# Eight-core sequence model: a second buffer for the weights' high halves, first-layer halves in the first stage, and chunk products one step later in the recurrence

## The chip, the cores and the metric

The kernel runs on all 8 cores of one Trainium2 chip. Each core computes one batch row and none exchanges data with another. The time is the device time in microseconds (us) of the slowest core. The engines are TensorE (PE), VectorE (DVE), ScalarE (ACT), GpSimd (POOL) and SyncE (SP), which issues the DMAs.

## The reference

One row has 512 tokens of 128 features. Four blocks follow one another, each `x = layernorm(x + block(x))`:

```python
p = fsmn_memory(x @ W1 + bias1);  block1 = p @ W2 + bias2        # 40 taps over time

for i in range(6):                                               # block 2
    q, k, v = split(shift_tokens(x) @ Wqkv[i])                   # 16 heads of 64
    q, k = rotary(l2norm(q) * q_scale[i]), rotary(l2norm(k) * k_scale[i])
    x = local_attention(q, k, v, window=32) @ Wo[i] + x
    x = ffn(shift_tokens(x)) + x

for i in range(2):                                               # block 3: a gated recurrence
    ni, fi = tanh(h_in @ Wi[i].T), h_in @ Wif[i].T
    for t in range(512):
        g = sigmoid(h @ Whf[i].T + bhf[i] + fi[t]);  h = h + g * (tanh(ni[t]) - h)
# then a gate over the result, and block 4: a mixture of 8 experts, 2 per token
```

## The kernel before

**Stages.** `stage_fsmn` computes block 1 in feature-major form (128 features on the partitions, 512 tokens in a row). `stage_layers` does the six layers in 24 items: item i is unit u = i mod 4 (128 tokens) of layer l = i div 4. `stage_recurrence` does block 3, the gate and the experts. Each stage is a block of instruction streams, one per engine, ordered by hand, with semaphores between them. All five engines leave a stage before the next begins.

**High and low halves.** The product with Wqkv is made in a reduced 32-bit format (F32R) from two halves. ACT copies a weight block of 128x512 into its high half (`split_hi`, L838 to L840), DVE subtracts that from the block for the low half (`split_lo`, L1036 to L1038), and PE adds three products (high x high, high x low, low x high) in L564. There are six such blocks per layer (0, 1 for q, 2, 3 for k, 4, 5 for v), one buffer `wqkv[HI]` and one `wqkv[LO]`, and a raw buffer `wraw` which DMAs fill. For the activations DVE casts (L1059) and subtracts (L1062) in the same way; the tile is `xs`. Since the high buffer is single, ACT's copy for the next layer waits until PE has used the block for the last item of the layer.

**The pipeline of items.** The streams of `stage_layers` run over steps s; in each, a function is called with a lag, and works on item s − lag. An item takes: projection (L564), rotation of q and k by a table that POOL makes (L1078, L1084 on DVE, the sum L962 and the scaling L971 on POOL), transposes on PE (L594) and copies of them on ACT (L800, L809), scores (L628 to L643), their maximum (L1116 on DVE), exponentials (L821), the product with v (L662), the output projection (L676), then the feed-forward net. POOL multiplies `table` by the layer's `scale` into `tab` (L934). `next_weights` places the halves of the next layer by pairs of blocks in the last item of a layer:

```python
if item(s, lag) is not None and (s - lag) % UNITS == UNITS - 1:
    for j in blocks:
        if s - lag < ITEMS - 1 or j < NQK:
            split_hi((s - lag) // UNITS + 1, j)
```

On ACT the pair (2, 3) stands with lag 2 ahead of `copy_o` and the exponentials, (4, 5) with lag 2 in the middle of a step and (0, 1) with lag 1 at its end. That makes steps 4l + 5, 4l + 5 and 4l + 4 of ACT's stream.

**The start of the second stage.** ACT makes all six high halves of layer 0 (L840). DVE makes xs, a memset, `centring` (L1207), waits for the DMA of `lru_vec`, makes `bias` (L1211), `gain` and the first columns of `tn`, then six low halves. POOL clears `vmix` and `vtok` (L1003, L1004). SP issues scale, the layer's other weights, then `lru_w` and `lru_vec` (L534, L535).

**The recurrence.** The two recurrent layers run step by step, the second LAG = CH + 5 = 21 steps behind the first, in chunks of CH = 16 steps. The state is held as a part and a value; a step is a scan on DVE (L1834), two scalings of Whf by the state on DVE (L1788), four column tiles of products on PE (L1481), and the sigmoid on ACT (L1694). Of the first layer's outputs DVE sums `h` at the last step of a chunk (L1843, AT_H = 15). From it PE makes the second layer's input product `ni` (AT_INPUT), the forget product (AT_FORGET), the bias product (AT_BIAS) and the product with the unscaled part (AT_HIDDEN), ACT makes the tanh (L1698) and the tanh of it (L1702), and DVE makes the difference of neighbouring columns, called change (L1798). The AT_ numbers say at which step of the chunk each stands; between two such products stand the products of both layers' steps.

## Time and profile before

| | us |
|---|---|
| median of 3 runs | 990.47 (988.07 to 1034.06) |
| the profiled execution: its time | 988.32 |
| the profiled execution: its span, core 5 (the slowest) | 986.5 |
| spans of the other cores | 977.2 to 985.9 |
| first stage | 0 to 40.75 |
| layers: start and fill of the pipeline | 40.75 to 115.6 |
| layers: the full pipeline, and its end | 115.6 to 549.1, to 588.3 |
| recurrence: both layers | 588.3 to 926.8 |
| gate and experts | 926.8 to 986.5 |

The span runs from the first to the last instruction of a core; the time has 1.8 us more. A row of a timeline gives start, length, engine, line, operation, the output and inputs by the program's names, and the number of instructions (x2: a run of two, whose length is that of both); in brackets stands how long the engine was idle before it, and what ended this. L with a number is a line of the kernel. PEclk is the granted clock of TensorE, 1.00 being full.

### The profile page before, as it was taken

What the parts mean: (1) busy time and instruction counts of PE and PEld (TensorE: products, weight loads), DVE (VectorE), ACT (ScalarE), POOL (GpSimd) and SP (SyncE); (2) the same over time, 40 slices, a digit from 0 to 9 for tenths busy, and PEclk for the clock granted to TensorE, in tenths of its full rate; (3) what the DMA queues carried; (4) which work ended last, traced back from release to release, by engine and by line L of the source; (5) the groups of instructions that cost most, each with busy time, mean ns of one, the idle gap of its engine ahead of it and who ended that gap; (6) DMA issues with size and microseconds to landing.
All of it is one profiled execution on the core that took longest, in us unless ns stands there. A gap on an engine that the chain in (4) does not pass through costs nothing. (4 is left out here: it accounts for less than half of the span.)

```text
span 986.5 us, 37604 instructions; the slowest of 8 cores (977.2 to 986.5 us)
## 1 busy us (share of the span) xinstructions
PE 834.7 (85%) x14714; PEld 665.2 (67%) x14714; DVE 842.7 (85%) x3314; ACT 661.3 (67%) x2474; POOL 476.6 (48%) x480
## 2 busy tenths in 40 slices
PE   6467999999999999999999877788788777777686
PEld 2235778878787787887878765666666666666453
DVE  7376889899899889989989538999999999999675
ACT  1125889998999898999999834554554555555333
POOL 0269979989998998998998310000000000000102
PEclk9658999999999999999999975555555555555689
DMA  4112020211202201021020000000000000000000
GB/s 117 49 43 75 13 63 13 86 47 29 76 12 73 71 19 63 13 87 46 24 77 13 12 17 16 5 4 4 5 4 4 4 5 4 5 5 4 1 1 11
DMA packets 16544, 30.07 MB, mean 30 GB/s; under 512 B 4056, under 2 KB 7408, under 8 KB 16368
## 3 DMA queue, kind: packets, MB, share of 16 engines
q1 hardware_dynamic: 16368, 27.68, 9.6%
q8 instruction: 116, 1.90, 0.8%
q14 instruction: 60, 0.49, 0.2%
HBM read 21.12 MB, written 0.26 MB: 22 GB/s over the span
## 5 line engine op out<-in xcount | busy, mean ns | idle before, releaser
L1788 DVE TENSOR_SCALAR sb_rec_scaled_w<-sb_keep_lru_w,sb_rec_state 128x128 f32<-128x128 f32 x1024 | 246.4, 281 | 1.6
L821 ACT ACTIVATE sb_lay_prob<-ps_lay_bankS,sb_lay_nmax,sb_lay_rn 128x128 f32<-128x128 f32 x384 | 172.0, 478 | 5.8 <-DVE sb_lay_nmax L1127 5.4
L564 PE MATMUL ps_lay_bankA<-sb_keep_wqkv,sb_lay_xs 128*128 128x512 f32 x432 | 142.4, 442 | 25.1 <-DVE sb_keep_wqkv L1038 13.7
L954 POOL TENSOR_TENSOR sb_lay_rn<-sb_lay_floor,sb_keep_power 128x8 f32<-128x8 f32 x96 | 160.8, 1675 | 4.2
L1834 DVE TENSOR_TENSOR_SCAN sb_rec_state<-sb_rec_factor,sb_rec_state 128x2 f32<-128x2 f32 x1024 | 143.5, 160 | 13.7 <-ACT sb_rec_factor L1694 5.7
L962 POOL TENSOR_TENSOR sb_lay_rot<-sb_lay_rot,sb_lay_rotb 128x512 f32<-128x512 f32 x96 | 124.1, 1303 | 0.4 <-DVE sb_lay_rotb L1084 0.4
L564 PEld LDWEIGHTS ps_lay_bankA<-sb_keep_wqkv,sb_lay_xs 128*128 128x128 f32 x432 | 74.3, 199 | 39.0 <-issue 13.9
L1481 PE MATMUL ps_keep_a0even<-sb_rec_factor,sb_rec_scaled_w 128*32 128x1 f32 x2040 | 72.9, 202 | 28.9 <-ACT sb_rec_factor L1694 6.9
L1481 PE MATMUL ps_keep_a0odd<-sb_rec_factor,sb_rec_scaled_w 128*32 128x1 f32 x2048 | 73.2, 202 | 26.1 <-DVE sb_rec_scaled_w L1788 4.8
L1694 ACT ACTIVATE sb_rec_factor<-ps_keep_a0even 128x1 f32<-128x1 f32 x256 | 44.2, 173 | 75.1 <-PE ps_keep_a0even L1481 74.8
L1694 ACT ACTIVATE sb_rec_factor<-ps_keep_a0odd 128x1 f32<-128x1 f32 x256 | 44.2, 173 | 71.1 <-PE ps_keep_a0odd L1481 71.0
L1481 PEld LDWEIGHTS ps_keep_a0even<-sb_rec_factor,sb_rec_scaled_w 128*32 128x32 f32 x2040 | 52.0, 142 | 51.8 <-DVE sb_rec_scaled_w L1788 30.7
L821 ACT ACTIVATION_READ_ACCUMULATOR sb_lay_prob<-ps_lay_bankS,sb_lay_nmax,sb_lay_rn 128x1 f32 x384 | 86.4, 225 | 0.0
L1764 POOL TENSOR_TENSOR sb_rec_base<-sb_keep_x,sb_keep_xn 128x256 f32<-128x256 f32 x2 | 1.7, 844 | 175.0 <-DVE sb_rec_state L1834 175.0
L1481 PEld LDWEIGHTS ps_keep_a0odd<-sb_rec_factor,sb_rec_scaled_w 128*32 128x32 f32 x2048 | 52.2, 142 | 48.5 <-DVE sb_rec_scaled_w L1788 33.1
L176 POOL TENSOR_TENSOR sb_rec_in_rstd<-sb_rec_in_var,sb_keep_power 128x1 f32<-128x1 f32 x4 | 2.2, 546 | 160.0 <-DVE sb_rec_in_var L172 160.0
L1481 PE MATMUL ps_rec_a1odd<-sb_rec_factor,sb_rec_scaled_w 128*32 128x1 f32 x2048 | 72.4, 200 | 4.7 <-ACT sb_rec_factor L1694 4.4
L1078 DVE TENSOR_TENSOR sb_lay_rot<-ps_lay_bankA,sb_lay_tab 128x512 f32<-128x512 f32 x96 | 65.3, 681 | 11.8 <-ACT sb_lay_sq L785 10.7
L785 ACT ACTIVATE sb_lay_sq<-ps_lay_bankA 128x512 f32<-128x512 f32 x96 | 60.5, 632 | 22.0 <-PE ps_lay_bankA L564 21.9
L1481 PE MATMUL ps_rec_a1even<-sb_rec_factor,sb_rec_scaled_w 128*32 128x1 f32 x2040 | 72.3, 201 | 0.8 <-ACT sb_rec_factor L1694 0.5
L1084 DVE TENSOR_TENSOR sb_lay_rotb<-ps_lay_bankA,sb_lay_tab 128x256 f32<-128x256 f32 x192 | 71.2, 411 | 0.6 <-POOL sb_lay_rot L962 0.6
L1116 DVE TENSOR_REDUCE sb_lay_smax<-ps_lay_bankS 128x8 f32<-128x1024 f32 x48 | 58.3, 1215 | 8.9 <-PE ps_lay_bankS L643 7.6
(351 smaller groups left out, 2199.4 us busy)
## 6 DMA issues: line engine op xcount, KB each, us to landing
sb_keep_wraw<-att_wqkv SPq DMA_DIRECT2D x36, 256.0 KB, 4.5
sb_lay_vmix<-sb_lay_vtok SPq DMA_DIRECT2D x48, 128.0 KB, 2.3
sb_lay_wo<-att_wo SPq DMA_DIRECT2D x6, 512.0 KB, 3.8
sb_lay_w<-ffn_w SPq DMA_DIRECT2D x6, 384.0 KB, 4.2
sb_keep_wraw<-moe_w SPq DMA_DIRECT2D x6, 256.0 KB, 4.1
sb_lay_w<-ffn_w SPq DMA_DIRECT2D x6, 192.0 KB, 4.1
sb_lay_scale<-att_scale SPq DMA_DIRECT2D x6, 128.0 KB, 4.4
sb_keep_lru_w<-lru_w SPq DMA_DIRECT2D x1, 576.0 KB, 6.9
```

The source lines that it names most:

```text
L564: last = pe.matmul(bank[:, :], xs[a][:, i % 2, :], wqkv[c][:, j, :], start=(n == 0), stop=(n == 2))
L785: act.activation(sq[:, j % 2, :], bankA[j % 2][:, :], ACT.Square).then_inc(sq_done, 1)
L821: last = act.activation(prob[:, place, :], bankS[:, q % 2, k * P:(k + 1) * P], ACT.Exp, bias=nmax[:, place:place + 1], scale=rn[:, i % 2, ...
L954: pool.tensor_tensor(rn[:, i % 2, j, :], floor[:, i % 2, j, :], keep["power"][:, 0:1].broadcast_to([P, HB]), ALU.pow).then_inc(rn_done, 1)
L962: pool.tensor_tensor(rot[:, i % 2, j, :], rot[:, i % 2, j, :], rotb[:, j % 2, :], ALU.add).then_inc(added, 1)
L1078: dve.tensor_tensor(rot[:, i % 2, j, :].rearrange("p (h e) -> p h e", e=DH), part, cos, ALU.mult).then_inc(rot_cos, 1)
L1084: last = dve.tensor_tensor(rotb[:, j % 2, :].rearrange("p (h e) -> p h e", e=DH)[:, :, a:a + H2], part[:, :, c:c + H2], sin, ALU.mult)
L1116: dve.tensor_reduce(smax[:, g * 2 * HQ:(g + 1) * 2 * HQ], bankS[:, :, :].rearrange("p b (h e) -> p (b h) e", e=P), AX.X, ALU.max, negate=T ...
L1481: last = pe.matmul(out[m:m + COLS, :], weights[:, m:m + COLS], src, start=start, stop=stop, skip_group_check=True)
L1694: act.activation(factor[n][:, 1, t:t + 1], column(n, t), ACT.Sigmoid, scale=-1.0).then_inc(kept_scaled[n], 1)
L1788: dve.tensor_scalar(scaled_w[n][:, t % 2, :], w[:, W_HF[n], :], v[n][:, t:t + 1], None, ALU.mult).then_inc(kept_scaled[n], 1)
L1834: dve.tensor_tensor_scan(state[n][:, BEFORE:TO, t + 1], factor[n][:, :, t], state[n][:, V:TO + 1, t], 0.0, ALU.mult, ALU.add).then_inc(v_d ...
```

## The change

Three parts.

**Start.** The six high halves of layer 0 are made by ACT in the first stage, right after its projection copy, and the six low halves by DVE there, between the sum of the taps and the convolution's result. `centring`, `bias`, `gain` and `tn` are made by DVE between the centring and the variance of the first stage's norm. POOL's memsets of `vmix` and `vtok`, and SP's DMAs of `lru_w`, `lru_vec` and the first `scale` go there too.

**Layers.** A second high buffer `whi1` is added, and layers alternate between the two; the low buffer stays single. ACT's copies are placed in items of their own: pair (0, 1) in step 4l + 2, (2, 3) in step 4l + 4, (4, 5) in step 4l + 5. DVE's low splits stay in place and take over the wait for the last use. SP issues the weights of layer l + 2 in the last item of a layer (before: those of l + 1 in the second). To make room, `tab` becomes single: its part for unit u is rewritten once the item before with the same u is rotated; and `b3rest` uses `xn`.

**Recurrence.** LAG is CH + 6; the bias product comes first (step 0), then input (1), forget (2), and hidden (4); the tanhs stand at 2 and 3; the change at 4, between the scans and the scalings.

```diff
@@ stage_fsmn: SP, ACT, POOL
+            sp.dma_start(keep["lru_w"][:, :, :], ins["lru_w"]).then_inc(keep["lru_in"], 16)
+            sp.dma_start(keep["lru_vec"][:, :], ins["lru_vec"]).then_inc(keep["lru_in"], 16)
+            sp.dma_start(keep["scale"][:, 0, :], ins["att_scale"][0:1, :].broadcast_to([P, 4 * DH])).then_inc(keep["scale_in"], 16)
...
+            for j, loaded in enumerate(keep["w_in"]):
+                act.wait_ge(loaded, 16)
+                act.activation(keep["wqkv"][0][:, j, :], keep["wraw"][:, j, :], ACT.Copy).then_inc(keep["w_hi"], 1)
...
+            pool.memset(keep["vmix"][:, :, :], 0.0)
+            pool.memset(keep["vtok"][:, SEQ // P - 1, :], 0.0)
@@ stage_fsmn: DVE
+            for j in range(len(keep["w_in"])):
+                dve.wait_ge(keep["w_hi"], j + 1)
+                dve.tensor_tensor(keep["wqkv"][1][:, j, :], keep["wraw"][:, j, :], keep["wqkv"][0][:, j, :].bitcast(F32),
+                                  ALU.subtract).then_inc(keep["w_lo"], 1)
...
             ln.dve_centre(dve, 1, y[:, :])
+            dve.wait_ge(keep["made"], 1)
+            dve.tensor_tensor(keep["centring"][:, :], keep["ident"][:, :], keep["mean"][:, :], ALU.subtract)
+            dve.wait_ge(keep["lru_in"], 32)
+            lru_vec = keep["lru_vec"]
+            for n in range(2):
+                dve.tensor_scalar(keep["bias"][:, n, :], keep["ident"][:, :], lru_vec[:, 1 + n:2 + n], None, ALU.mult)
+            dve.tensor_scalar(keep["gain"][:, :], lru_vec[:, 0:1], 1.0, None, ALU.add)
+            for n in range(2):
+                dve.tensor_copy(keep["tn"][:, n, 0:1], lru_vec[:, 4 + n:5 + n])
             ln.dve_floor(dve, 1, ALU.add, 1e-5)
@@ stage_layers
-        wqkv = keep["wqkv"]
+        whi = [keep["wqkv"][0], f.sb("whi1", [P, 3 * INNER // BANK, BANK], F32R)]
+        wlo = keep["wqkv"][1]
...
-                if u == 1:
-                    qkv_weights(l + 1)
                 if u == UNITS - 1 and l + 1 < DEPTH:
                     late_weights(l + 1)
+                    qkv_weights(l + 2)
@@ stage_layers: ACT
-                if l:
-                    act.wait_ge(qk_ps if j < NQK else v_ps, l * UNITS * NQK - NQK + j + 1 if j < NQK else l * UNITS * NV - NV + j - NQK + 1)
-                act.activation(wqkv[HI][:, j, :], wraw[:, j, :], ACT.Copy).then_inc(w_hi, 1)
+                if l > 1:
+                    act.wait_ge(v_ps, (l - 1) * UNITS * NV)
+                act.activation(whi[l % 2][:, j, :], wraw[:, j, :], ACT.Copy).then_inc(w_hi, 1)
...
-                if item(s, lag) is not None and (s - lag) % UNITS == UNITS - 1:
+                if item(s, lag) is not None and (s - lag) % UNITS == blocks[0] // 2 + 1:
...
-                need(pool, rot_sin, (i - 2 * UNITS + 1) * NQK)
+                need(pool, rot_sin, (i - UNITS + 1) * NQK)
@@ stage_layers: DVE
                 dve.wait_ge(w_hi, l * NBLK + j + 1)
+                if l:
+                    dve.wait_ge(qk_ps if j < NQK else v_ps, l * UNITS * NQK - NQK + j + 1 if j < NQK else l * UNITS * NV - NV + j - NQK + 1)
@@ stage_recurrence
-    LAG = CH + 5
+    LAG = CH + 6
...
-    AT_INPUT, AT_FORGET, AT_BIAS, AT_HIDDEN = 0, 1, 2, 3
-    AT_TANH, AT_TANH_TANH, AT_CHANGE, AT_H = 1, 2, 3, CH - 1
+    AT_BIAS, AT_INPUT, AT_FORGET, AT_HIDDEN = 0, 1, 2, 4
+    AT_TANH, AT_TANH_TANH, AT_CHANGE, AT_H = 2, 3, 4, CH - 1
```

The order of instructions at three places. First DVE at the end of stage 1 and the start of stage 2, before (`fsmn` names are stage 1, `lay` stage 2):

```order
L340 SCALAR_TENSOR_TENSOR sb_fsmn_y<-ps_fsmn_conv,sb_fsmn_bias,sb_fsmn_xf 128x512
L86 TENSOR_TENSOR sb_fsmn_ln_yc<-sb_fsmn_y,ps_fsmn_ln_bank 128x512
L100 TENSOR_SCALAR sb_fsmn_ln_var<-ps_fsmn_ln_bank 128x4
...
L1059 CAST sb_lay_xs<-sb_keep_x 64x128 x2
L1062 TENSOR_TENSOR sb_lay_xs<-sb_keep_x,sb_lay_xs 64x128 x2
L1206 MEMSET sb_lay_xa 128x1
L1207 TENSOR_TENSOR sb_keep_centring<-sb_keep_ident,sb_keep_mean 128x128
L1211 TENSOR_SCALAR sb_keep_bias<-sb_keep_ident,sb_keep_lru_vec 128x128 x2
L1212 TENSOR_SCALAR sb_keep_gain<-sb_keep_lru_vec 128x1
L1214 COPY sb_keep_tn<-sb_keep_lru_vec 128x1 x2
L1038 TENSOR_TENSOR sb_keep_wqkv<-sb_keep_wraw,sb_keep_wqkv 128x512 x6
L1078 TENSOR_TENSOR sb_lay_rot<-ps_lay_bankA,sb_lay_tab 128x512
```

and after:

```order
L349 TENSOR_TENSOR sb_keep_wqkv<-sb_keep_wraw,sb_keep_wqkv 128x512 x6
L352 SCALAR_TENSOR_TENSOR sb_fsmn_y<-ps_fsmn_conv,sb_fsmn_bias,sb_fsmn_xf 128x512
L86 TENSOR_TENSOR sb_fsmn_ln_yc<-sb_fsmn_y,ps_fsmn_ln_bank 128x512
L356 TENSOR_TENSOR sb_keep_centring<-sb_keep_ident,sb_keep_mean 128x128
L360 TENSOR_SCALAR sb_keep_bias<-sb_keep_ident,sb_keep_lru_vec 128x128 x2
L361 TENSOR_SCALAR sb_keep_gain<-sb_keep_lru_vec 128x1
L363 COPY sb_keep_tn<-sb_keep_lru_vec 128x1 x2
L100 TENSOR_SCALAR sb_fsmn_ln_var<-ps_fsmn_ln_bank 128x4
...
L1076 TENSOR_TENSOR sb_lay_xs<-sb_keep_x,sb_lay_xs 64x128 x2
L1220 MEMSET sb_lay_xa 128x1
L1092 TENSOR_TENSOR sb_lay_rot<-ps_lay_bankA,sb_lay_tab 128x512
```

Everything between the difference of xs and the first rotation, but for one memset, now stands in stage 1.

Second, ACT in the layers, in the last item of a layer, before (`gl` is the gelu of the feed-forward net, `oT` the attention's output, `prob` the exponentials):

```order
L875 ACTIVATE sb_lay_gl<-ps_lay_bankW,sb_lay_vec 128x128
L785 ACTIVATE sb_lay_sq<-ps_lay_bankA 128x512
L875 ACTIVATE sb_lay_gl<-ps_lay_bankW,sb_lay_vec 128x128 x2
L840 ACTIVATE sb_keep_wqkv<-sb_keep_wraw 128x512 x2
L832 ACTIVATE sb_lay_oT<-ps_lay_bankO 128x512
L821 ACT_TABLE_LOAD
L821 ACTIVATE sb_lay_prob,sb_lay_psum<-ps_lay_bankS,sb_lay_nmax,sb_lay_rn 128x128 x4
```

and after, one step of ACT's stream earlier:

```order
L892 ACTIVATE sb_lay_gl<-ps_lay_bankW,sb_lay_vec 128x128
L802 ACTIVATE sb_lay_sq<-ps_lay_bankA 128x512
L892 ACTIVATE sb_lay_gl<-ps_lay_bankW,sb_lay_vec 128x128 x2
L857 ACTIVATE sb_keep_wqkv<-sb_keep_wraw 128x512 x2
L849 ACTIVATE sb_lay_oT<-ps_lay_bankO 128x512
L838 ACT_TABLE_LOAD
L838 ACTIVATE sb_lay_prob,sb_lay_psum<-ps_lay_bankS,sb_lay_nmax,sb_lay_rn 128x128 x4
```

The pair (2, 3) keeps its neighbours, but belongs to step 4l + 4 instead of 4l + 5. The pair (0, 1), two blocks in a place like it later in the step, leaves step 4l + 4.

Third, PE in the recurrence, steps 0 to 3 of a chunk before; `a0` and `a1` are the gates of the first and second layer, `ni` the second layer's input product:

```order
L1481 MATMUL ps_rec_ni<-sb_rec_h,sb_keep_lru_w 32x16 x4
L1481 MATMUL ps_keep_a0even<-sb_rec_factor,sb_rec_scaled_w 32x1 x4
L1481 MATMUL ps_rec_a1odd<-sb_rec_factor,sb_rec_scaled_w 32x1 x4
L1481 MATMUL ps_rec_a1even<-sb_rec_h,sb_keep_lru_w 32x16 x4
L1481 MATMUL ps_keep_a0even<-sb_rec_factor,sb_rec_scaled_w 32x1 x4
L1481 MATMUL ps_rec_a1odd<-sb_rec_factor,sb_rec_scaled_w 32x1 x4
L1481 MATMUL ps_rec_a1even<-sb_keep_ones,sb_keep_bias 32x16 x4
L1481 MATMUL ps_keep_a0even<-sb_rec_factor,sb_rec_scaled_w 32x1 x4
L1481 MATMUL ps_rec_a1odd<-sb_rec_factor,sb_rec_scaled_w 32x1 x4
L1481 MATMUL ps_rec_a1even<-sb_keep_tn,sb_keep_lru_w 32x16 x4
```

and after:

```order
L1485 MATMUL ps_rec_a1even<-sb_keep_ones,sb_keep_bias 32x16 x4
L1485 MATMUL ps_keep_a0even<-sb_rec_factor,sb_rec_scaled_w 32x1 x4
L1485 MATMUL ps_rec_a1odd<-sb_rec_factor,sb_rec_scaled_w 32x1 x4
L1485 MATMUL ps_rec_ni<-sb_rec_h,sb_keep_lru_w 32x16 x4
L1485 MATMUL ps_keep_a0even<-sb_rec_factor,sb_rec_scaled_w 32x1 x4
L1485 MATMUL ps_rec_a1odd<-sb_rec_factor,sb_rec_scaled_w 32x1 x4
L1485 MATMUL ps_rec_a1even<-sb_rec_h,sb_keep_lru_w 32x16 x4
```

The product that reads `h` first, ni, stands a step's products of both layers later than before. On DVE the change (L1798 before, L1802 after) moves from the end of step 3 to between the scans and the scalings of step 4:

```order
L1834 SCALAR_TENSOR_TENSOR sb_rec_state<-sb_rec_factor,sb_rec_state 128x2 x2
L1788 TENSOR_SCALAR sb_rec_scaled_w<-sb_keep_lru_w,sb_rec_state 128x128 x2
L1798 TENSOR_TENSOR sb_rec_state<-sb_keep_tn 128x16
L1834 SCALAR_TENSOR_TENSOR sb_rec_state<-sb_rec_factor,sb_rec_state 128x2 x2
L1788 TENSOR_SCALAR sb_rec_scaled_w<-sb_keep_lru_w,sb_rec_state 128x128 x2
```

and after:

```order
L1838 SCALAR_TENSOR_TENSOR sb_rec_state<-sb_rec_factor,sb_rec_state 128x2 x2
L1792 TENSOR_SCALAR sb_rec_scaled_w<-sb_keep_lru_w,sb_rec_state 128x128 x2
L1838 SCALAR_TENSOR_TENSOR sb_rec_state<-sb_rec_factor,sb_rec_state 128x2 x2
L1802 TENSOR_TENSOR sb_rec_state<-sb_keep_tn 128x16
L1792 TENSOR_SCALAR sb_rec_scaled_w<-sb_keep_lru_w,sb_rec_state 128x128 x2
```

The scalings of that step now stand behind the change.

## Rows read from the trace of the kernel before

**Rows 1.** Windows: stretch, length, busy of PE, PEld, DVE, ACT, POOL; PEclk; DMA.
```profile
53.40:115.60 62.20, 48.28 (x351) 34.04 (x352) 46.32 (x95) 33.18 (x99) 54.80 (x62) 0.80 0.14 39
115.60:549.10 433.50, 416.81 (x4564) 345.32 (x4564) 394.94 (x888) 399.82 (x1145) 392.65 (x378) 1.00 0.16 47
```

**Rows 2.** Timeline of DVE, 27 to 36.5 us: start, length, engine, line, operation.
```profile
30.18 0.75 DVE L340 SCALAR_TENSOR_TENSOR sb_fsmn_y<-ps_fsmn_conv,sb_fsmn_bias,sb_fsmn_xf 128x512 f32<-128x512 f32 x1 [4.38 <-PE ps_fsmn_conv L288]
...
35.46 0.16 DVE L100 TENSOR_SCALAR sb_fsmn_ln_var<-ps_fsmn_ln_bank 128x4 f32<-128x4 f32 x1 [2.62 <-PE ps_fsmn_ln_bank L95]
```

**Rows 3.** Timeline of all engines, 40.7 to 57 us.
```profile
41.12 2.62 DVE L1059 CAST sb_lay_xs<-sb_keep_x 64x128 fp32r<-64x128 f32 x2 [0.65 <-DVEq L221]
...
43.78 0.60 DVE L1062 TENSOR_TENSOR sb_lay_xs<-sb_keep_x,sb_lay_xs 64x128 fp32r<-64x128 f32 x2
...
47.48 1.40 POOL L934 TENSOR_TENSOR sb_lay_tab<-sb_keep_table,sb_lay_scale 128x256 f32<-128x256 f32 x2 [3.82 <-DMA sb_lay_scale<-att_scale]
...
51.99 0.48 DVE L1211 TENSOR_SCALAR sb_keep_bias<-sb_keep_ident,sb_keep_lru_vec 128x128 f32<-128x128 f32 x2 [7.17 <-DMA sb_keep_lru_vec<-lru_vec]
...
52.57 3.69 DVE L1038 TENSOR_TENSOR sb_keep_wqkv<-sb_keep_wraw,sb_keep_wqkv 128x512 fp32r<-128x512 f32 x6
...
53.40 2.90 PE L564 MATMUL ps_lay_bankA<-sb_keep_wqkv,sb_lay_xs 128*128 128x512 f32 x6 [13.66 <-DVE sb_keep_wqkv L1038]
55.06 0.60 ACT L785 ACTIVATE sb_lay_sq<-ps_lay_bankA 128x512 f32<-128x512 f32 x1 [10.53 <-PE ps_lay_bankA L564]
56.19 0.68 DVE L1078 TENSOR_TENSOR sb_lay_rot<-ps_lay_bankA,sb_lay_tab 128x512 f32<-128x512 f32 x1
```

**Rows 4.** Windows of two items, from maximum to maximum: the second has the layer's end.
```profile
179.60:199.60 20.00, 19.81 (x227) 16.67 (x228) 17.75 (x41) 19.11 (x55) 18.15 (x19) 1.00 0.16 51
199.60:222.50 22.90, 20.64 (x227) 16.66 (x228) 21.71 (x47) 20.56 (x58) 19.69 (x19) 1.00 0.20 59
```

**Rows 5.** Timeline of PE at the end of a layer, and in an ordinary item.
```profile
213.00 1.95 PE L676 MATMUL ps_lay_bankW<-sb_lay_oT,sb_lay_wo 128*128 128x128 f32 x16
215.19 0.63 PE L594 MATMUL ps_keep_a0odd<-sb_keep_ident,sb_lay_rot 128*128 128x128 f32 x4 [0.24 <-ACT sb_lay_qT L800]
...
217.38 0.96 PE L564 MATMUL ps_lay_bankA<-sb_keep_wqkv,sb_lay_xs 128*128 128x512 f32 x3 [1.07 <-DVE sb_lay_xs L1062]
...
275.40 1.95 PE L676 MATMUL ps_lay_bankW<-sb_lay_oT,sb_lay_wo 128*128 128x128 f32 x16
277.18 0.60 PE L594 MATMUL ps_keep_a0even<-sb_keep_ident,sb_lay_rot 128*128 128x128 f32 x4
```

**Rows 6.** Timeline of ACT, DVE and POOL at the end of the layer.
```profile
209.71 1.17 ACT L840 ACTIVATE sb_keep_wqkv<-sb_keep_wraw 128x512 fp32r<-128x512 f32 x2
...
212.65 2.45 DVE L1038 TENSOR_TENSOR sb_keep_wqkv<-sb_keep_wraw,sb_keep_wqkv 128x512 fp32r<-128x512 f32 x2
...
212.84 1.72 POOL L962 TENSOR_TENSOR sb_lay_rot<-sb_lay_rot,sb_lay_rotb 128x512 f32<-128x512 f32 x1
```

**Rows 7.** Timeline of DVE in the recurrence, one chunk and the steps around it.
```profile
713.11 0.17 DVE L1843 TENSOR_TENSOR sb_rec_h<-sb_rec_state,sb_keep_tn 128x16 f32<-128x16 f32 x1
713.19 0.23 DVE L1834 TENSOR_TENSOR_SCAN sb_rec_state<-sb_rec_factor,sb_rec_state 128x2 f32<-128x2 f32 x2
...
714.00 0.26 DVE L1834 TENSOR_TENSOR_SCAN sb_rec_state<-sb_rec_factor,sb_rec_state 128x2 f32<-128x2 f32 x2
...
717.70 0.28 DVE L1834 TENSOR_TENSOR_SCAN sb_rec_state<-sb_rec_factor,sb_rec_state 128x2 f32<-128x2 f32 x2
...
723.00 0.17 DVE L1843 TENSOR_TENSOR sb_rec_h<-sb_rec_state,sb_keep_tn 128x16 f32<-128x16 f32 x1
...
725.76 0.35 DVE L1834 TENSOR_TENSOR_SCAN sb_rec_state<-sb_rec_factor,sb_rec_state 128x2 f32<-128x2 f32 x2
...
726.42 0.28 DVE L1834 TENSOR_TENSOR_SCAN sb_rec_state<-sb_rec_factor,sb_rec_state 128x2 f32<-128x2 f32 x2
```

**Rows 8.** Waits of PE, 600 to 926 us: what for, us in total, times, longest.
```profile
PE ps_rec_ni L1481 <- DVE sb_rec_h L1843: 11.1, 28, 0.6
```

75 lines of the change are left out of this document (31 added, 44 removed).

## The prediction

> **What bounds the kernel now.** I read the windows by stage first, then the timeline where a stage changes its bound, then the waits. Of the 986.5 us of the span, 433.5 are the full pipeline of the layers, where TensorE (PE) is busy for 416.8, VectorE (DVE) for 394.9, ACT for 399.8 and POOL for 392.7: PE bounds it, and the other three are close behind [rows 1]. In the 62.2 us in which that pipeline fills, POOL is busy for 54.8 and PE for 48.3, so the fill goes at POOL's pace [rows 1]. Ahead of the fill stands a hole: PE waits 13.66 us for its first projection [rows 3]. At the end of a layer an item takes 22.9 us where the one before took 20.0 [rows 4]. The recurrence is a chain of scan, scaling, product and sigmoid, one step after another, and its waits name one spot: PE waits 28 times for `sb_rec_h`, 11.1 us in all [rows 8].
>
> **Part 1, the start.** The hole is a queue on DVE. The casts of xs end at 43.74 instead of in half a microsecond, the difference ends at 44.38, then DVE stands 7.17 us for the DMA of lru_vec until 51.99, computes four small things, and makes the six low halves in 3.69 us from 52.57; PE starts at 53.40 and the first rotation at 56.19, as DVE finishes its last half [rows 3]. All of this goes to the first stage. There DVE idles 4.38 us before the convolution's result and 2.62 before the variance [rows 2]; the six splits (3.69) fit into the first with 0.7 to spare, and the small ones (0.6 from 51.99 to 52.57 [rows 3], and the centring of a 128x128 tile, by my estimate 1 us together) into the second with 1.5 to spare. ACT has nothing in the program there between its projection copy and the square of the norm, so its six copies (0.59 each by the pair at 209.71 [rows 6], 3.5 us) are free. The DMA of lru_vec follows the weights on SP's queue, so that it can't hold the second stage any more. Price in stage 1: nothing. If the low halves came 0.7 us late the excess would push the result of the stage by that much; I take 0 and keep +1.
>
> In the second stage the first xs needs casts and difference. The difference, two operations over the same tiles, takes 0.60; left alone the two casts take no longer, by my estimate, and xs is ready at 41.12 + 0.60 + 0.60 = 42.3. In the trace the casts took 2.62 [rows 3], while POOL cleared vmix and vtok (L1003, L1004). These memsets go to stage 1, but the products of the table, 1.40 for two [rows 3], come there in their place, since their scale now lands early. If each cast waits for one of them, xs is ready at 42.3 + 1.4 = 43.7; I take one and a bit, 43.1. From there on nothing is ahead of PE: ACT's square came 55.06 − 53.40 = 1.66 after PE's start and took 0.60 [rows 3], so the rotation starts at 43.1 + 1.66 + 0.60 + 0.05 = 45.4 instead of 56.19, a gain of 10.8 (ends: 10.2 and 11.6). Since the fill is POOL's, and POOL's chain hangs on the rotation, all of it moves as a block, and I carry the 10.8 through whole.
>
> The Trainium skill (SBUF — State Buffer, section "Who interferes with whom") says that DVE and GpSimd share one pair of SBUF ports, which an instruction in a two-port mode, as casts can be, holds to its end. The stretched casts agree with it. By the rule taken strictly, both casts and the difference (it reads two SBUF tiles) each wait for a table product, and the rotation starts at 46.7, a gain of 9.5.
>
> **Part 2, the layers.** The second high buffer allows ACT's copies before the last item of a layer has used the old ones. What does it release? At the boundary DVE is busy for 21.71 of 22.9 us, PE only for 20.64 [rows 4], and the waits there are for DVE: PE waits 1.07 at 217.38 for the difference of xs [rows 5], which is late because the two low halves at 212.65 took 2.45 us (0.61 each at the start [rows 3]), stretched by POOL's sum at 212.84 [rows 6]. The splits stay where they were in DVE's order, all six of them, at 0.61 or more each: 3.7 us of additional DVE work at a boundary which is 2.9 longer. ACT's copy at 209.71 had been done for 1.8 us when DVE took it up. So an earlier high half buys nothing: gain 0 (ends: 0, and the full 2.9 × 5 = 14.5 if the splits then meet no POOL work and find gaps).
>
> It has a price. The pair (2, 3) stands first in ACT's step, ahead of the output copy and four exponentials, and is moved from the boundary step to the ordinary step before. What it does to PE is seen by comparing the same place with and without it: from the start of the output projection (L676) to the next transposes (L594) 215.19 − 213.00 = 2.19 us with the pair, 277.18 − 275.40 = 1.78 without [rows 5]. PE in an ordinary item has no slack (19.81 of 20.00 busy [rows 4]), so the 0.41 is lost: 0.41 × 5 = 2.1. In the boundary step it is returned only if DVE doesn't bound there. The pair (0, 1) moves to a place two steps earlier, late in ACT's step, where the following copies have slack; 0. The waits added on the low splits (for the last projection with the old half) stood on ACT before, and are met by the time DVE gets there; 0. DMAs: the next weights are now issued once per layer, a layer ahead, behind the copies of vmix; nobody waits for them for 60 us. The single table is rewritten item by item after its last rotation, four items of 20 us ahead: 0.
>
> The Trainium skill (TensorE: Matmul & The Clock Gate, section "Architectural detail: the array is 16× 32×32, not 1× 128×128") says that ACT takes its instructions strictly in order. By this alone, all that stands behind the pair would be 1.17 us late, and five ordinary items would lose 5.9 us instead of 2.1; the rows show that PE feels 0.41 of it.
>
> **Part 3, the recurrence.** A chunk of 16 steps takes 723.00 − 713.11 = 9.89 from h to h [rows 7]. Scan to scan, step 0 takes 714.00 − 713.19 = 0.81 and step 4 726.42 − 725.76 = 0.66; the h sum pushes the chain by 713.19 − 713.11 = 0.08 as it stands on DVE between a scaling and a scan, and the change of the same 16 columns does the same at the end of step 3 [rows 7]. From 714.00 to 717.70 are six steps, with the change's 0.08 and step 4's 0.07 in them: (3.70 − 0.15) / 6 = 0.59 for a plain one. So 16 plain steps would be 9.44, step 0 is 0.22 over and step 4 0.07, and 0.16 are the two small operations. After the change PE has at step 0 the product with the bias, which waits for nothing, and takes up h one step later, long done. So the 0.22 goes. The change of layer 2's input goes into step 4 behind the scans and in front of the scalings; with LAG one step longer it is needed at step 5, and the 0.07 goes too, I take it. The 0.16 of the two small operations stay. Gain 0.29 × 30 full chunks = 8.7, with the first and last chunks 9.0. Against it one more step in all, 0.59. Net 8.4. Ends: 6.2 if the 0.07 stays (32 × 0.07 = 2.2), 11.0 if the change hides wholly in the time between a scan and its scaling (32 × 0.08 = 2.6).
>
> **The sum.** 10.8 + 8.4 − 2.1 = 17.1 against the profiled execution: its span 986.5, its time 988.3, so 971.2. The median of the three runs shown lies 2.2 above the profiled one and the fastest at 988.07, so I add a little: 971.5.
>
> **Rivals.** (A) The boundaries lose their excess as well. For it: the full 2.9 us are there to be taken, ACT is busy for 20.56 of the 22.9 [rows 4], and high halves that are ready early take a dependency from DVE, which is why its splits met POOL at 212.65 and not elsewhere. Against: DVE, not ACT, is at its limit there. Two thirds of 14.5 and no 2.1: 971.5 − 9.7 − 2.1 = 959.7.
> (B) The fill doesn't carry the gain. POOL starts with table products whenever DVE's new work lets it and PE's first products come at a lower clock (0.80 granted over the fill [rows 1]); if half of the 10.8 is lost until the pipeline is full, 971.5 + 5.4 = 976.9. Against it: POOL is busy for 54.8 of the 62.2 us, whatever comes before.
> (C) Slower: the change in step 4 has both scalings queued behind it on DVE, and waits for the double tanh, which ACT makes at step 3, a step later than before. If this value comes after the scans of step 4, both layers' scalings, then their products and sigmoids stand. It decides once the double tanh ends later than the scans of step 4; at worst a step per chunk, 32 × 0.59 = 18.9, while the 8.4 of part 3 is gone: 971.5 + 8.4 + 18.9 = 998.8. Against it: ACT has from its place in step 3 to the scans of step 4 most of a step of 0.59 for one operation on 16 columns.
> (D) The change doesn't do what it says in the recurrence: PE still waits, for the product after h is only pushed from step 0 to step 1 and opens with the same weights to load. Then only the start counts, less 2.1 and the extra step: 971.5 + 9.0 = 980.5.
>
> **How the numbers follow.** Mine 0.66, own range 966 to 976 (start 10.2 to 11.6, recurrence 6.2 to 11.0, layers from −2.1 to 0 and some of A's side); A 0.13, B 0.10, C 0.03, D 0.08. 8 in 10 lie between 962 and 979. A change of over 2% is what a measurement of this kernel tells from none: 988.3 × 0.98 = 968.5 for the profiled execution, 970.7 for the median. That lies within my own range: about 0.3 of my case is faster than that, nearly all of A, none of the others: 0.33. Slower by over 2% would be above 1008: less than C's worst, 0.01. The rest, 0.66, lies within 2%.
>
> **What would show it.** Right: PE's first projection near 43.2 and the first rotation near 45.4; the wait of PE for `sb_rec_h` gone from the list and a chunk of 9.60 from h to h; boundary items at 22 to 23 us as before, ordinary items before them longer by 0.4. Wrong: a boundary near 20; a chunk still at 9.8, or DVE waiting for the tanh of ACT in the recurrence; an idle DVE before L100 in stage 1 that ends with a DMA; a fill that takes more than 62 us.

## The result and the profile after

| | us |
|---|---|
| before, median | 988.43 (988.07 to 990.47) |
| after, median | 975.58 (974.08 to 976.33) |
| ratio | 0.9863, 95% interval 0.9839 to 0.9886 |
| profiled execution after: span of the slowest core (core 1) | 974.4 (before 986.5) |

Some executions of a kernel fall into a slower state of the chip (before: one of four, at 1034.06 us); the medians and ratios from here on leave them out. The change gains 1.4%. The forecast was 971.5 us, a gain of 17; the medians lie 12.9 apart, the spans of the slowest cores in the two profiled executions 12.1, and the mean spans of the eight cores 14.7. The measured time lies in the range, 0.4 from its upper end, and the forecast is too good by 4. It is a change of under 2%, which was given 0.66. Where the gain lies, stretch by stretch, as the mean of the eight cores of the profiled executions (an item runs from maximum to maximum, as in [rows 4]; between the third maximum and the last are 21 items):

| stretch | before | after | gain | forecast |
|---|---|---|---|---|
| first cast of xs to first rotation | 15.1 | 4.4 | 10.7 | 10.8 |
| first rotation to third maximum (the fill) | 59.6 | 60.1 | −0.5 | 0 |
| the 21 items | 429.8 | 434.1 | −4.3 | −2.1 |
| recurrence, first scan to last | 336.7 | 328.6 | 8.1 | 8.4 |
| all else | 141.4 | 140.6 | 0.8 | 0 |

The places where the three parts were expected to show are read next, on the slowest core.

DVE at the end of the first stage, after (compare [rows 2]), and the start of the second (compare [rows 3]):

```profile
26.12 3.69 DVE L349 TENSOR_TENSOR sb_keep_wqkv<-sb_keep_wraw,sb_keep_wqkv 128x512 fp32r<-128x512 f32 x6
30.83 0.75 DVE L352 SCALAR_TENSOR_TENSOR sb_fsmn_y<-ps_fsmn_conv,sb_fsmn_bias,sb_fsmn_xf 128x512 f32<-128x512 f32 x1 [1.01 <-PE ps_fsmn_conv L291]
...
35.98 0.16 DVE L100 TENSOR_SCALAR sb_fsmn_ln_var<-ps_fsmn_ln_bank 128x4 f32<-128x4 f32 x1 [1.72 <-PE ps_fsmn_ln_bank L95]
```

```profile
41.32 0.93 DVE L1073 CAST sb_lay_xs<-sb_keep_x 64x128 fp32r<-64x128 f32 x2 [0.32 <-PEq L221]
41.44 1.40 POOL L948 TENSOR_TENSOR sb_lay_tab<-sb_keep_table,sb_keep_scale 128x256 f32<-128x256 f32 x2
...
42.29 1.03 DVE L1076 TENSOR_TENSOR sb_lay_xs<-sb_keep_x,sb_lay_xs 64x128 fp32r<-64x128 f32 x2
...
43.37 2.93 PE L581 MATMUL ps_lay_bankA<-sb_keep_wqkv,sb_lay_xs 128*128 128x512 f32 x6 [3.10 <-DVE sb_lay_xs L1076]
...
45.05 0.60 ACT L802 ACTIVATE sb_lay_sq<-ps_lay_bankA 128x512 f32<-128x512 f32 x1 [3.13 <-PE ps_lay_bankA L581]
45.76 0.69 DVE L1092 TENSOR_TENSOR sb_lay_rot<-ps_lay_bankA,sb_lay_tab 128x512 f32<-128x512 f32 x1 [2.32 <-ACT sb_lay_sq L802]
```

In stage 1 both idle gaps of DVE are shorter (1.01 and 1.72 instead of 4.38 and 2.62) and still end with PE, so what was moved there costs nothing. In stage 2 the first rotation comes 45.76 − 41.32 = 4.44 us after the start of the casts; before it was 56.19 − 41.12 = 15.07. The gain is 10.6 on these two cores. Before, the eight cores took from 13.0 to 16.6; after, all take 4.4.

The waits of PE in the recurrence after, which had the wait for `sb_rec_h` at their head before [rows 8]:

```profile
PE ps_keep_a0even L1485 <- ACT sb_rec_factor L1698: 6.5, 28, 0.3
PE ps_rec_a1odd L1485 <- ACT sb_rec_factor L1698: 4.6, 16, 0.3
```

It is gone. The rows of DVE in a chunk after, to set beside [rows 7]:

```profile
706.64 0.17 DVE L1851 TENSOR_TENSOR sb_rec_h<-sb_rec_state,sb_keep_tn 128x16 f32<-128x16 f32 x1
706.73 0.23 DVE L1838 TENSOR_TENSOR_SCAN sb_rec_state<-sb_rec_factor,sb_rec_state 128x2 f32<-128x2 f32 x2
...
707.32 0.28 DVE L1838 TENSOR_TENSOR_SCAN sb_rec_state<-sb_rec_factor,sb_rec_state 128x2 f32<-128x2 f32 x2
...
709.09 0.28 DVE L1838 TENSOR_TENSOR_SCAN sb_rec_state<-sb_rec_factor,sb_rec_state 128x2 f32<-128x2 f32 x2
...
709.29 0.17 DVE L1802 TENSOR_TENSOR sb_rec_state<-sb_keep_tn 128x16 f32<-128x16 f32 x1
...
709.76 0.29 DVE L1838 TENSOR_TENSOR_SCAN sb_rec_state<-sb_rec_factor,sb_rec_state 128x2 f32<-128x2 f32 x2
...
716.26 0.17 DVE L1851 TENSOR_TENSOR sb_rec_h<-sb_rec_state,sb_keep_tn 128x16 f32<-128x16 f32 x1
```

Step 0 takes 707.32 − 706.73 = 0.59, a plain step. Step 4 takes 709.76 − 709.09 = 0.67 with the change inside it; before, step 3 had the change and step 4 another 0.07. A chunk from h to h takes 9.62 instead of 9.89.

The layers hold the surprise. By "boundary" is meant the item at a layer's end; there are five. The windows of three items of one layer after (from maximum to maximum; the columns are those of [rows 4]), the third of them a boundary, and of another boundary:

```profile
150.64:170.18 19.54, 18.97 (x206) 15.67 (x205) 17.20 (x43) 18.35 (x54) 18.66 (x20) 1.00 0.06 15
170.18:190.73 20.55, 20.16 (x227) 16.71 (x228) 17.82 (x41) 19.14 (x55) 18.65 (x19) 1.00 0.07 15
190.73:213.56 22.83, 20.33 (x227) 16.54 (x227) 21.68 (x46) 19.35 (x55) 19.14 (x19) 1.00 0.18 52
...
273.55:297.98 24.43, 21.92 (x227) 17.42 (x227) 21.70 (x46) 19.46 (x55) 19.58 (x20) 0.93 0.25 79
```

The item ahead of the boundary takes 20.55 (before 20.0 [rows 4]). ACT's busy time in the boundary item fell by one pair, 20.56 to 19.35, and the boundary is as long as it was, with DVE at 21.68. The last row has a lower mean clock, 0.93, and 1.6 us more. All 21 items, to set beside the second row of [rows 1]:

```profile
106.30:545.60 439.30, 419.62 (x4563) 346.69 (x4564) 394.42 (x888) 397.21 (x1143) 392.92 (x378) 0.99 0.16 46
```

On the slowest core the full pipeline is 5.8 us slower (439.3 against 433.5), on the mean of the eight 4.3. Five items ahead of a boundary or of the last item take 0.55 more each, 2.8 together. The five boundaries take 3.9 more: three are at 24.4 and two at 22.8, where before one was at 24.4, three were at 22.8 and one at 22.0. The other items give back 0.9. PE's timeline at a boundary after, to set beside [rows 5]:

```profile
183.54 1.95 PE L693 MATMUL ps_lay_bankW<-sb_lay_oT,sb_lay_wo 128*128 128x128 f32 x16
185.70 0.63 PE L611 MATMUL ps_keep_a0even<-sb_keep_ident,sb_lay_rot 128*128 128x128 f32 x4 [0.21 <-ACT sb_lay_qT L817]
...
208.47 0.97 PE L581 MATMUL ps_lay_bankA<-sb_keep_wqkv,sb_lay_xs 128*128 128x512 f32 x3 [1.58 <-DVE sb_lay_xs L1076]
210.20 0.49 PE L701 MATMUL ps_lay_bankW<-sb_lay_xs,sb_keep_mean 128*128 128x128 f32 x2 [0.75 <-DVE sb_lay_xs L1166]
```

The first two rows are the ordinary item, which now has the pair: 2.16 from L693 to L611, where [rows 5] had 1.78 without it and 2.19 with it. That is 0.38 of the 0.55 which the item is longer; where the rest arises is not shown. The third row is the boundary: PE arrives half a microsecond earlier and waits 1.58 instead of 1.07 for the same xs. What ACT gives back there, DVE keeps. DVE's rows just ahead of these two waits:

```profile
207.32 0.46 DVE L1073 CAST sb_lay_xs<-sb_keep_x 64x128 fp32r<-64x128 f32 x2
207.81 0.60 DVE L1076 TENSOR_TENSOR sb_lay_xs<-sb_keep_x,sb_lay_xs 64x128 fp32r<-64x128 f32 x2
...
208.77 1.37 DVE L1166 COPY sb_lay_xs<-sb_lay_xa 64x128 f32<-64x128 f32 x2
```

### The profile page after: what moved, and what is told of

It reads as the page before. It is cut to its first block and busy times, and to the rows that moved or that the text cites. A ratio compares the mean times of both kernels' runs of the same rounds, so it can differ in the third digit from the quotient of the medians.

```text
span 974.4 us, 37633 instructions; the slowest of 8 cores (961.9 to 974.4 us)
## 1 busy us (share of the span) xinstructions
PE 844.6 (87%) x14714; PEld 674.8 (69%) x14714; DVE 836.3 (86%) x3314; ACT 665.2 (68%) x2474; POOL 476.7 (49%) x480
## 3 DMA queue, kind: packets, MB, share of 16 engines
q1 hardware_dynamic: 16368, 27.68, 10.2%
## 5 line engine op out<-in xcount | busy, mean ns | idle before, releaser
L581 PE MATMUL ps_lay_bankA<-sb_keep_wqkv,sb_lay_xs 128*128 128x512 f32 x288 | 101.6, 439 | 12.6 <-DVE sb_lay_xs L1076 6.3
L1698 ACT ACTIVATE sb_rec_factor<-ps_keep_a0odd 128x1 f32<-128x1 f32 x256 | 43.8, 171 | 62.2 <-PE ps_keep_a0odd L1485 58.3
L1092 DVE TENSOR_TENSOR sb_lay_rot<-ps_lay_bankA,sb_lay_tab 128x512 f32<-128x512 f32 x96 | 65.4, 682 | 20.2 <-ACT sb_lay_sq L802 12.8
L802 ACT ACTIVATE sb_lay_sq<-ps_lay_bankA 128x512 f32<-128x512 f32 x96 | 60.1, 628 | 17.7 <-PE ps_lay_bankA L581 17.5
L581 PE MATMUL ps_lay_bankA<-sb_lay_whi,sb_lay_xs 128*128 128x512 f32 x144 | 63.6, 443 | 4.8 <-DVE sb_lay_xs L1076 4.8
```

Of the source, the lines that this page charges most:

```text
L581: last = pe.matmul(bank[:, :], xs[a][:, i % 2, :], c[:, j, :], start=(n == 0), stop=(n == 2))
L802: act.activation(sq[:, j % 2, :], bankA[j % 2][:, :], ACT.Square).then_inc(sq_done, 1)
L1092: dve.tensor_tensor(rot[:, i % 2, j, :].rearrange("p (h e) -> p h e", e=DH), part, cos, ALU.mult).then_inc(rot_cos, 1)
L1698: act.activation(factor[n][:, 1, t:t + 1], column(n, t), ACT.Sigmoid, scale=-1.0).then_inc(kept_scaled[n], 1)
```

## The experiments

Nine kernels. The first three take back or move one part of the changed kernel, the fourth adds a second low buffer to it, and the fifth moves one part of the changed kernel again. The other four start from the fourth. In the expectations T1, T2 and T3 are rival theories. "Late" is a place behind `centred_square` in ACT's step, the "head" the place ahead of `copy_o` and the exponentials.

### One high buffer again

```diff
-        whi = [keep["wqkv"][0], f.sb("whi1", [P, 3 * INNER // BANK, BANK], F32R)]
+        whi = [keep["wqkv"][0], keep["wqkv"][0]]
...
-                if item(s, lag) is not None and (s - lag) % UNITS == blocks[0] // 2 + 1:
+                if item(s, lag) is not None and (s - lag) % UNITS == UNITS - 1:
```

(and `split_hi` has its old wait for the last use again; the single table and the new places of the DMAs stay)

> The changed kernel with the second high buffer taken out again: one buffer, ACT's three pairs back at their old steps; start and recurrence as changed. Theory T1 (the layers part of the change only costs: the pair (2, 3) in an ordinary item makes it 20.56 instead of 19.97 us, five times, 3.0 us, and PE's longer wait of 1.58 us at the boundary brings more stretches of lower clock there): 970 to 973 us, items ahead of the boundary back at 19.97, PE's wait at the boundary back at 1.1. Rival T2 (the second buffer is neutral or gains, the 4 us missing from the forecast lie in the start or the recurrence): 975 to 979.

Measured: 967.88, ratio to before 0.9791 (0.9773 to 0.9809): 7.7 us faster than the changed kernel, and faster than T1 had it. Its windows ahead of a boundary and over it, and over the 21 items:

```profile
166.38:186.36 19.98, 19.53 (x225) 16.68 (x228) 17.82 (x42) 19.09 (x55) 18.14 (x19) 1.00 0.07 16
186.36:209.21 22.85, 20.33 (x225) 16.59 (x228) 21.68 (x45) 20.44 (x58) 19.61 (x19) 1.00 0.19 55
```

```profile
105.00:536.90 431.90, 410.11 (x4521) 345.04 (x4564) 394.25 (x888) 398.33 (x1145) 393.13 (x378) 1.00 0.17 47
```

Items ahead of a boundary are back at 19.98, and the 21 items of the slowest core take 431.9 instead of 439.3, nearly the whole 7.7. On the mean of the eight cores they take 430.4 instead of 434.1, 3.7 less. The slowest core pays twice that, since it has three boundaries at 24.4 and two at 22.8 in the changed kernel, and one and two here. So the second high buffer, with the places of the copies that come with it, costs 7.7 us of the time, and the rest of the change alone gains 2.1% (interval 1.9 to 2.3).

### The old recurrence

The recurrence's part is taken back, the rest is as changed:

```diff
-    LAG = CH + 6
+    LAG = CH + 5
...
-    AT_BIAS, AT_INPUT, AT_FORGET, AT_HIDDEN = 0, 1, 2, 4
-    AT_TANH, AT_TANH_TANH, AT_CHANGE, AT_H = 2, 3, 4, CH - 1
+    AT_INPUT, AT_FORGET, AT_BIAS, AT_HIDDEN = 0, 1, 2, 3
+    AT_TANH, AT_TANH_TANH, AT_CHANGE, AT_H = 1, 2, 3, CH - 1
```

(and the code of the steps in its old order)

> The changed kernel with the recurrence as it was before (LAG 21, input product at step 0, change at step 3). T1 (the recurrence's gain is the wait for h, 0.22 a step 0, and 0.07 a step 4, less one step): chunk 9.89 instead of 9.62, 975.6 + 8.0 = 983.6, range 982 to 986. T2 (part of the gain of the recurrence is given back elsewhere, so that it is worth less than its rows say): 978 to 981.

Measured: 983.5, ratio 0.9952 (0.9929 to 0.9975). T1 holds: 7.9 us are lost, and by the rows they are (9.89 − 9.62) × 31 − 0.6 = 7.8. On the mean of the eight cores the recurrence, first scan to last, takes 336.9 instead of 328.6.

### The pair late

```diff
                 gelu(s, 2, 5)
-                next_weights(s, (2, 3), 2)
                 copy_o(s, 1, 4)
...
                 next_weights(s, (0, 1), 1)
+                next_weights(s, (2, 3), 1)
                 copy_p(s, 1, 3)
```

> The changed kernel with only ACT's copies of blocks 2 and 3 moved: from the head of step 4l + 4, ahead of the exponentials, to the late place of the step before, where (0, 1) stands in its own step. T1 (it is the place that costs, not the copies): items ahead of the boundary 19.97 instead of 20.56, five times 0.6: 972 to 974, boundary as it is. T2 (ACT's load costs wherever it stands): 975 to 977, with the 0.6 in another item.

Measured: 968.00, ratio 0.9789 (0.9772 to 0.9807), the time of the kernel with one high buffer, and faster than T1 had it. The item with the pair and the one ahead of the boundary:

```profile
147.80:167.34 19.54, 18.98 (x206) 15.68 (x205) 17.18 (x43) 19.27 (x56) 18.65 (x20) 1.00 0.07 15
167.34:187.29 19.95, 19.78 (x227) 16.67 (x228) 17.80 (x41) 18.38 (x54) 18.13 (x19) 1.00 0.07 16
```

ACT is busy for 19.27 of the first and it takes 19.54 as without the pair. It is the place that costs, as T1 says; two copies behind `centred_square` cost nothing. The kernel also gained 4.7 us more than the 2.9 that the items account for (20.55 − 19.97, five times), which the counts below take up.

### A second low buffer

```diff
-        wlo = keep["wqkv"][1]
+        wlo = [keep["wqkv"][1], f.sb("wlo1", [P, 3 * INNER // BANK, BANK], F32R)]
...
-            def next_weights(s, blocks, lag):
-                if item(s, lag) is not None and (s - lag) % UNITS == UNITS - 1:
+            def next_weights(s, part):
+                l, k = divmod(s - 2, UNITS)
+                j = 2 * k + part
+                if s >= 2 and k < 3 and (l + 1 < DEPTH or (l + 1 == DEPTH and j < NQK)):
+                    split_lo(l + 1, j)
```

(on DVE; part 0 is called after `ended`, part 1 where the pairs (0, 1) and (4, 5) stood. ACT's three pairs all stand at the late place, so beside the kernel above, the pair (4, 5) has moved too.)

> The changed kernel with a second low buffer too: DVE makes one low half at each of two places in three items instead of six in the boundary item; ACT's three pairs stand at the late place of three items. T1 (the boundary's 2 to 4.4 us over an ordinary item are DVE's six low halves, met by POOL): boundaries at 20 to 20.6, other items up to 0.3 longer, 958 to 966 us. T2 (DVE has no room in ordinary items: 1.23 more on 17.8 of 19.8 busy, with POOL beside it, is paid there in full): items 20.5 to 21, 970 to 976. T3 (the boundary is long for another reason, such as the weights' arrival): 22 as before and 973 to 978.

Measured: 958.56, ratio 0.9699 (0.9678 to 0.9720), 9.4 less than with the pair late. Its windows, the third being the boundary item:

```profile
146.71:166.50 19.79, 19.26 (x206) 15.65 (x205) 17.58 (x43) 19.39 (x56) 18.86 (x18) 1.00 0.07 15
166.50:186.72 20.22, 20.05 (x227) 16.63 (x228) 18.63 (x43) 19.24 (x55) 19.49 (x19) 1.00 0.07 15
186.72:206.95 20.23, 20.07 (x227) 16.63 (x228) 18.65 (x43) 18.20 (x53) 19.51 (x19) 1.00 0.10 23
```

Boundaries take 20.2 on all cores, 40 of 40, with PE busy for 20.07 of them, and no lower clock. T1 holds: DVE's six low halves in one item made the boundary, and spread over three items they cost 0.25 in each of the two ordinary ones (19.54 and 19.97 without them).

### Where the stretches of lower clock come

In every kernel with DVE's six splits in the boundary item, a boundary takes 22.0, 22.8 or 24.4 us (24.2 to 25.4). At 22.8 PE has a second wait, the 0.75 for L1166 above; at 24.4 it has that wait and then a stretch of 3.4 us (once 6.8) at half the clock, the lower of its two levels, which begins 18.9 to 20.3 us into the item. One such stretch in the changed kernel, and what PE did before it:

```profile
126.53:129.95 3.42, 3.42 (x21) 2.00 (x19) 2.07 (x6) 1.48 (x4) 2.93 (x4) 0.50 0.87 301
123.00:126.50 3.50, 1.65 (x7) 1.13 (x8) 3.28 (x10) 2.16 (x6) 2.53 (x2) 1.00 0.41 80
```

In the 3.50 us before the clock fell, which hold most of the two waits, PE was busy for 1.65. Whether there is a second wait is settled between DVE and POOL, within a few nanoseconds. Here are a boundary with it (core 1) and one without (core 0) of the changed kernel:

```profile
208.77 1.37 DVE L1166 COPY sb_lay_xs<-sb_lay_xa 64x128 f32<-64x128 f32 x2
209.01 1.04 POOL L985 TENSOR_TENSOR sb_lay_rot<-sb_lay_rot,sb_lay_rn 128x512 f32<-128x512 f32 x1
```

```profile
205.06 0.47 DVE L1166 COPY sb_lay_xs<-sb_lay_xa 64x128 f32<-64x128 f32 x2
205.30 1.13 POOL L985 TENSOR_TENSOR sb_lay_rot<-sb_lay_rot,sb_lay_rn 128x512 f32<-128x512 f32 x1
```

POOL's scaling of q or k begins 0.24 to 0.25 us after the first of DVE's two copies, just when the second is due. In the first case the second copy ends only after POOL's operation, in the second POOL takes 0.09 longer and DVE loses nothing. All 240 boundaries of the six kernels with six splits in one item (the five of the table and the one tried after it) are like one or the other, to within 0.01: 112 have the copies at 1.37 and POOL at 1.04, 128 the copies at 0.47 and POOL at 1.13. Counted over the five boundaries of eight cores in one profile each:

| kernel | second wait, of 40 | of these with lower clock |
|---|---|---|
| before | 10 | 4 |
| one high buffer | 16 | 5 |
| pair late | 18 | 5 |
| changed | 17 | 10 |
| changed, old recurrence | 21 | 12 |

The lower clock never comes without the second wait. The kernels of the last two rows have the pair at the head of an ordinary item; up to the end of the layers they are the same program, so that they are two samples of one thing. They have the lower clock in about twice as many boundaries as the others. That made a theory: the looser item right ahead of the boundary is the reason. It was tried by moving the pair one item further ahead:

```diff
-                if item(s, lag) is not None and (s - lag) % UNITS == blocks[0] // 2 + 1:
+                if item(s, lag) is not None and (s - lag) % UNITS == (1, 1, 3)[blocks[0] // 2]:
```

> The changed kernel with ACT's copies of blocks 2 and 3 again at the head of a step, ahead of the exponentials, but one step earlier, 4l + 3, so that the item ahead of the boundary is free of them. T1 (the head of the step costs its 0.6 in whatever item it stands, and it is the looser item right ahead of the boundary that makes stretches of lower clock there likelier): the item two ahead of the boundary 20.2 instead of 19.55 us, the one ahead 19.97, such stretches in some 5 of 40 boundaries as with one high buffer, 971 to 973. T2 (the stretches come from PE's longer wait of 1.58 us in the boundary, or by chance): 10 or more of 40, 974 to 977. T3 (the head costs only beside the boundary): 968, as with the pair late.

Measured: 978.09, ratio 0.9869 (0.9831 to 0.9908), slower than all three theories had it.

```profile
149.70:170.15 20.45, 19.34 (x206) 15.72 (x205) 17.00 (x42) 19.39 (x56) 19.13 (x20) 1.00 0.06 14
170.15:190.08 19.93, 19.76 (x227) 16.66 (x228) 17.79 (x42) 18.20 (x53) 17.73 (x19) 1.00 0.07 16
```

The item two ahead takes 20.45 (0.9 more than 19.55), the one ahead 19.93, and yet the second wait comes 30 times of 40 and the lower clock 20 times. The part of T1 on the item right ahead falls. So does the part of T2 on the longer wait of PE, for the kernel with the pair late has nearly the same wait (1.54 to 1.57) and 5 of 40. T3 falls by the 20.45. Plain chance is unlikely too: in this kernel four cores of the eight had the lower clock at the same three boundaries, the first, third and fourth, and not at the others, so the moment at which a boundary comes seems to count. Why the race between the copy and POOL falls one way more often in one kernel than in another, and which boundaries with a second wait then lose the clock, stays open. Shown is that all 56 stretches come behind a second copy held up by POOL (L1166 at 1.37), and that the kernels with the low halves spread over three items have neither: there POOL's scaling begins only when both copies are done (all 40 boundaries, the copies at 0.47).

### The start, in two halves

From here on the kernel with two low buffers is the one that is changed. The low halves of layer 0 back in the second stage:

```diff
-            for j in range(len(keep["w_in"])):
-                dve.wait_ge(keep["w_hi"], j + 1)
-                dve.tensor_tensor(keep["wqkv"][1][:, j, :], keep["wraw"][:, j, :], keep["wqkv"][0][:, j, :].bitcast(F32),
-                                  ALU.subtract).then_inc(keep["w_lo"], 1)
...
             dve.memset(xa[:, 0:1], 0.0).then_inc(ready, 1)
+            for j in range(NBLK):
+                split_lo(0, j)
```

> From here on the base is the kernel with two low buffers (959.6 us), because its boundaries have no stretches of lower clock that blur small differences. Here the six low halves of layer 0 go back to the start of the second stage, behind xs. T1 (what stood on the path was the later of two chains, and without the wait for lru_vec DVE is free of its splits 3.7 us after xs, when ACT's square is ready 2.4 us after it): first rotation 1.3 to 2.5 us later, 960.5 to 962.5. T2 (they add in full): 963.3.

Measured: 958.43, 959.25 and 972.38, ratio 0.973 (0.963 to 0.983): the time resolves nothing. The trace does:

```profile
41.86 0.93 DVE L1068 CAST sb_lay_xs<-sb_keep_x 64x128 fp32r<-64x128 f32 x2 [0.32 <-PEq L221]
...
44.01 3.70 DVE L1047 TENSOR_TENSOR sb_keep_wqkv<-sb_keep_wraw,sb_keep_wqkv 128x512 fp32r<-128x512 f32 x6
...
47.63 0.68 DVE L1087 TENSOR_TENSOR sb_lay_rot<-ps_lay_bankA,sb_lay_tab 128x512 f32<-128x512 f32 x1
```

The first rotation comes 5.77 after the casts begin, against 4.44: 1.3 later, as T1 says, not 3.7.

The DMAs of the recurrence's weights and what DVE makes of them back in the second stage:

```diff
             late_weights(0)
+            sp.dma_start(keep["lru_w"][:, :, :], ins["lru_w"]).then_inc(keep["lru_in"], 16)
+            sp.dma_start(keep["lru_vec"][:, :], ins["lru_vec"]).then_inc(keep["lru_in"], 16)
...
             dve.memset(xa[:, 0:1], 0.0).then_inc(ready, 1)
+            dve.wait_ge(keep["lru_in"], 32)
```

(followed by `bias`, `gain` and `tn`)

> The kernel with two low buffers, with the DMAs of lru_w and lru_vec and DVE's small operations on them back in the second stage, where the kernel before had them; the low halves stay in the first. T1 (DVE stands for lru_vec as before, 7 us and more, with the first rotation behind it): first rotation 7 to 9 us later, fill as long as it was, 966.5 to 969. T2 (the fill of the pipeline, bound by POOL, takes up a part): 961 to 965.

Measured: 964.97, ratio 0.9775 (0.9702 to 0.9849).

```profile
40.97 0.93 DVE L1065 CAST sb_lay_xs<-sb_keep_x 64x128 fp32r<-64x128 f32 x2 [0.32 <-PEq L221]
...
50.23 0.48 DVE L1216 TENSOR_SCALAR sb_keep_bias<-sb_keep_ident,sb_keep_lru_vec 128x128 f32<-128x128 f32 x2 [7.14 <-DMA sb_keep_lru_vec<-lru_vec]
...
50.81 0.68 DVE L1084 TENSOR_TENSOR sb_lay_rot<-ps_lay_bankA,sb_lay_tab 128x512 f32<-128x512 f32 x1
```

The rotation comes 9.84 after the casts begin on this core, 5.4 later than 4.44 and short of the 7 to 9 expected: the 2.32 us for which DVE otherwise stands for ACT's square (the row at 45.76 above) now lie inside its wait of 7.14. Over the eight cores the rotation is 6.5 later on average, and the spans are 7.7 longer. The time itself lies at the upper end of T2's range and below T1's, because the rotation was delayed less than T1 had it; the mechanism of T2 is not seen, for the fill takes 61.3 on average, against 60.7 without the delay. Most of the 10.6 us of the start is thus the wait for the DMA of six columns of `lru_vec`. The low halves alone cost 1.3; the rest is that they stand behind this wait. That POOL's memsets and the DMA of the first scale had to move too was not tried by itself. By [rows 3] the first table products ended only at 47.48 + 1.40 = 48.88, and a rotation at 45.76 needs the first of them.

### The two small operations of a chunk

The change behind the scalings of step 4, instead of ahead of them:

```diff
-                r = making(s, AT_CHANGE)
-                if r is not None:
-                    dve.wait_ge(tn1_done, r + 1)
-                    change(1, max(r * CH - 1, 0), SEQ if (r + 1) * CH == SEQ else (r + 1) * CH - 1).then_inc(delta[1], 1)
                 for n, t in cells(s):
                     if t + 1 < SEQ:
                         scale_weights(n, t + 1)
+                r = making(s, AT_CHANGE)
...
```

> The kernel with two low buffers, with DVE's change of step 4 behind the scalings instead of between them and the scans. T1 (the scan of the next step, which reads it, then waits as step 4's did before the change, 0.07 in 32 chunks): chunk 9.69 instead of 9.62, 961.8. T2 (the 0.07 came from the hidden product at step 3, not from the change's place): chunk 9.62, 959.6.

Measured: 961.31, two runs, ratio 0.9709 (0.9678 to 0.9740), 2.7 more than with two low buffers; the expectation took that kernel's time as 959.6. The steps around the change:

```profile
672.62 0.17 DVE L1800 TENSOR_TENSOR sb_rec_state<-sb_keep_tn 128x16 f32<-128x16 f32 x1
672.70 0.35 DVE L1836 TENSOR_TENSOR_SCAN sb_rec_state<-sb_rec_factor,sb_rec_state 128x2 f32<-128x2 f32 x2
...
673.36 0.28 DVE L1836 TENSOR_TENSOR_SCAN sb_rec_state<-sb_rec_factor,sb_rec_state 128x2 f32<-128x2 f32 x2
```

The scan of the pair behind the change takes 0.35 and its step 0.66 again, as at 725.76 before [rows 7]; chunks take 9.68 instead of 9.61, 2.2 us in all. T1 holds: the 0.07 hangs on the scan that reads what the change has just written.

POOL makes both operations in chunks 16 to 31:

```diff
+            for r in range(NCH // 2, NCH):
+                pool.wait_ge(v_done[0], (r + 1) * CH + 1)
+                pool.tensor_tensor(h0[:, r * CH:(r + 1) * CH], v[0][:, r * CH + 1:(r + 1) * CH + 1],
+                                   tn[:, 0, r * CH + 2:(r + 1) * CH + 2], ALU.add).then_inc(h_made, 1)
+                pool.wait_ge(tn1_done, r + 1)
+                first, last = r * CH - 1, SEQ if (r + 1) * CH == SEQ else (r + 1) * CH - 1
+                pool.tensor_tensor(step_to[1][:, first:last], tn[:, 1, first + 1:last + 1], tn[:, 1, first + 2:last + 2],
+                                   ALU.subtract).then_inc(delta[1], 1)
```

> The kernel with two low buffers, with the h sum and the change of chunks 16 to 31 made by POOL, which is idle there; chunks 0 to 15 stay on DVE, so one trace shows both. T1 (the 0.16 to 0.18 of a chunk are the two operations on DVE's chain and nothing else): chunks of the second half 9.44 to 9.48 instead of 9.62, 16 x 0.16 = 2.6, 957.0. T2 (POOL's operations stall DVE's two-input scans, or are late for PE at step 1): second half 9.62 or more, 959.6 or more.

Measured: 956.92, ratio 0.9664 (0.9642 to 0.9686), the fastest kernel of the study.

```profile
768.42 0.54 DVE L1798 TENSOR_SCALAR sb_rec_scaled_w<-sb_keep_lru_w,sb_rec_state 128x128 f32<-128x128 f32 x2
768.88 0.27 DVE L1844 TENSOR_TENSOR_SCAN sb_rec_state<-sb_rec_factor,sb_rec_state 128x2 f32<-128x2 f32 x2
```

```profile
768.46 0.22 POOL L1764 TENSOR_TENSOR sb_rec_h<-sb_rec_state,sb_keep_tn 128x16 f32<-128x16 f32 x1 [6.76 <-DVE sb_rec_state L1844]
...
777.97 0.22 POOL L1764 TENSOR_TENSOR sb_rec_h<-sb_rec_state,sb_keep_tn 128x16 f32<-128x16 f32 x1 [6.77 <-DVE sb_rec_state L1844]
```

Chunks of the second half take 9.50 (777.97 − 768.46 = 9.51), those of the first 9.61: 0.11 is saved where T1 had 0.14 to 0.18. That is 16 × 0.11 = 1.8 us, and the time is 1.6 lower. The rest is seen in the pair of scalings beside POOL's sum, 0.54 instead of 0.48. So there is some of T2 in it, about a third of the saving.

## Why the prediction was right and where it was off

**The hole at the start** was worked out as 10.8 and measured as 10.6. The estimate of what the casts would meet held: from the first cast to the end of the last difference it was 43.32 − 41.32 = 2.00 us, and 43.1 − 41.12 = 1.98 was forecast. The two casts took 0.93 and the two differences 1.03, longer than their 0.46 and 0.60 at a quiet place (207.32 and 207.81 above) by 0.47 and 0.43. The Trainium skill (SBUF — State Buffer, section "Who interferes with whom") says that of two instructions which need the shared port pair the one that issues second is blocked until the first ends. The rows agree in kind: each delay is shorter than one table product of 0.70. The strict reading in the prediction, three whole products, gave 2.1 us of delay where the rows have 0.9.

**The recurrence** was worked out as 8.4. The chunk went from 9.89 to 9.62, and taking the part out again cost 7.9. Each term is confirmed by itself: the wait for h in the timeline, the 0.07 by the kernel with the change behind the scalings, the two small operations by the kernel that gives them to POOL. Rivals (C) and (D) are out: over the recurrence after the change DVE's waits name only the sigmoid's output and its own scalings, no tanh, and PE's name no h.

**The fill** carried nearly all of the gain: from the first rotation it took 60.1 us instead of 59.6. Counted from PE's first projection on the slowest core it is 62.9 instead of the 62.2 before, so the limit of 62 that the prediction named as a sign of being wrong was already passed by the kernel before. Rival (B) is out, also by the kernel with the DMA back in stage 2, whose 6.5 us at the rotation are there at the end.

**The layers** are the step that failed, in the size of two terms: the prediction took 2.1 us off for the pair (2, 3), and put the boundary at 0. The pair cost 0.57 an item (19.98 to 20.55), 2.9 together, since the 0.41 of the one place that was measured isn't all of it. And the second high buffer as a whole cost 7.7 us, as one high buffer instead of two shows. The boundary's term of 0 was right in its reason (DVE bounds it: PE waits 1.58 instead of 1.07, and the shortest boundaries take 22.0 in both kernels). What it left out is that a boundary has three lengths, and that the time is that of the core with most of the long ones. With the pair at the head of the item ahead, 10 and 12 of 40 boundaries lost the clock, and 4 or 5 did in the three other kernels. That the time still fell within the range is luck in part: the slow ends of the prediction's own terms add up to 971.5 + 0.6 + 2.2 = 974.3 (10.2 at the start, 6.2 in the recurrence), and only the last 1.7 us of the stated range, for which it gives no term, take in 975.58.

**Rival (A)** was a wrong reading that pointed to the right place. The excess of 2 to 4 us is there to be taken, but not by early high halves; with early low halves 9.4 us of it came.

## What to carry to other kernels

When a stage is bound by two engines in turn, moving work of a third out of its boundary gains nothing and can cost where the work lands: price the place of arrival in the item that has no slack, and ask which engine ends last at the place it left. A small DMA that only feeds a later stage must have landed before its engine reaches the wait, or the wait must stand behind the urgent work. Here the first was done, by issuing it a stage earlier; leaving the DMA where it was, with DVE's wait behind the first rotation, was not tried. With many cores, each with its own draw of collisions, look at the slowest core and at the mean: the slowest lay 6.6 us above the mean of the eight in the changed kernel, and 3.1 in the one with two low buffers, where the cause of the collision (here six operations in one item) was gone.

## What was not expected

The stretches of half clock in the middle of a full pipeline cost 1.6 us of time each, and come only behind two waits of PE of 1.1 to 1.6 and 0.75 us in one item. How often they come differs by a factor of four between kernels that differ in the place of two copies, from 5 to 20 of 40, and neither the item ahead nor the first wait's length explains it. Nor was it expected that the second wait would hang on which of two engines comes first within nanoseconds, at 0.24 to 0.25 us after the same instruction in all 240 boundaries.
